# Conditioned attention over 128 sequences: the setup work is cut into pieces among the first sequences, v's weight gets a maximum of its own, and all five engines get new orders

## The chip, the cores and the metric

The program runs on one core of a Trainium2 chip. The metric is the time of one execution on the device, in microseconds (us). The engines are PE (TensorE, the matrix multiplier), DVE (VectorE), ACT (ScalarE), POOL (GpSimd) and SP (SyncE, which here only issues transfers). Each works through its own list of instructions in order, and an instruction that waits for a semaphore holds up all that stand behind it on its engine.

## The reference

For each of 128 sequences x of 128 tokens by 512 features:

```python
xn = layer_norm(x, norm_g, norm_b)
q = (xn @ Wq + bq); k = (xn @ Wk + bk); v = (xn @ Wv + bv)     # 16 heads of 32
q = softmax(q, axis=-1)            # over the 32 features of a head
k = softmax(k, axis=1)             # over the tokens
ctx = einsum('bnhd,bnhl->bhdl', k, v)
y = einsum('bnhd,bhdl->bnhl', q, ctx)
emb_out = silu(cond) @ emb_W + emb_b
scale, shift = split(emb_out, 2)
h = layer_norm(y, sn_g, sn_b) * (1 + scale) + shift
out = x + cond * (silu(h) @ out_W + out_b)
```

## The kernel before

Every big product is made of three 16-bit products: each operand is split into a high half (`_hi`) and a low rest (`_lo`), and `three` (L290) multiplies hi by hi, hi by lo and lo by hi. So that the halves keep their precision, each weight is first scaled by the largest sum of its absolute values, and the three sums are brought together over the 128 partitions by one `partition_all_reduce` on POOL (L771), which writes the factors of q, k and v at once. The weight of v takes part with its largest absolute entry (L572).

All work is written in slots. In slot n an engine issues one block for each stage of the pipeline, each block for another sequence. For sequence b the stages are: `xin` is loaded; DVE takes its statistics (`xst`, `xmv`, `xve`), POOL raises the variance to the power -1/2 (`xrs`), DVE makes `xnm`, ACT normalizes (`ps_x`) and rounds to the high half, DVE makes the low half (x16), SP turns both (`xT`). PE then projects v, k and q into `ps_v`, `ps_k`, `ps_q`. For k: the maximum over tokens (`ps_s`, L753), two small steps to the exponent's bias (`knb`), the exponentials on ACT, the low half on DVE (`k16`), the turn `kT`. For q: `q32`, the maximum of each head (`qmx`), the difference `qd` on POOL, exponentials and high half on ACT (`qe`, `qh`), sums and low half on DVE (`qsum` L750, `ql` L657), the turn `qT`. Then `ctx` on PE into `ps_cy`, masked (`maskr` on POOL, `ctx32`) and split (`c_hi` ACT, `c_lo` POOL L808); y on PE into the same bank; y's normalization (`yrs` on POOL, `yhat` on ACT); its turn on PE (`ps_yT`, L357, here called yT); the affine step on ACT (`u`, which reads the tables `tabs`), the tanh (`th`), the product `s32` (DVE), `s_hi` (ACT), `s_lo` (POOL L828); the output product o into `ps_o`; and `o1` (DVE), `o2` and the sum with the residual (POOL, L839), and the store.

In slot n PE issues: yT(n-3), q(n-1), v(n), y(n-2), k(n), o(n-3), ctx(n-1). Each of these waits for the bank that it writes to be read empty.

The setup stands in whole functions that `slots` calls ahead of a slot: `{-1: turn_vectors, 0: biases, 1: embed}` on PE, `{-1: vectors, 0: first_weights, 1: out_factor, 2: bounds, 3: tables}` on DVE, `{0: reduce_weights, 1: reduce_out, 2: reduce_bounds, 3: tables}` on POOL. POOL's setup has three partition_all_reduce: of the weights' maxima (`wmax`), of the output weight's sum (`omax`, L776), of a bound on h (`bnd`, L782). `tables` needs `bnd`, `u` needs `tables`, and `s_lo` and o come behind `u`.

In the trace a tile that lies over another bears the latter's name: th is shown as `w_v` and `s32` and the output tile as `w_q`, the masks and ctx32 as `w_k`, o1 and o2 as `w_o`, gate and yhat as `embw`.

Of the kernel before, what the change touches and what calls it, by code (L numbers as in the profile page):

```python
# [31 lines left out]
P = 128  # L32
# [25 lines left out]
def cond_attention(nc, x, cond, norm_g, norm_b, Wq, bq, Wk, bk, Wv, bv, emb_W, emb_b, sn_g, sn_b,  # L58
                   out_W, out_b, out):
    with ExitStack() as ctx:  # L60
# [112 lines left out]
        in_rows, in_bias, in_emb, in_cond = (sem(f"in_{k}") for k in ("rows", "bias", "emb", "cond"))  # L173
        pool_zero, pool_const, mask_zero, mask_set = (sem(k) for k in ("pool_zero", "pool_const", "mask_zero", "mask_set"))
        cols_ps, cols_rdy, bias_ps, bias_rdy = (sem(k) for k in ("cols_ps", "cols_rdy", "bias_ps", "bias_rdy"))
        wsum_rdy, wmax1_rdy, wmax_rdy, fac_link, gw_rdy, whi_rdy, split_rdy = (sem(k) for k in ("wsum_rdy", "wmax1_rdy", "wmax_rdy", "fac_link", "gw_rdy", "whi_rdy", "split_rdy"))
# [34 lines left out]
        def slots(one, before):  # L211

            for n in range(FIRST, LAST):
                if n in before:
                    before[n]()
                one(n)

        KEYS = "kvq"

        @block.sync  # L220
        def _(sp):
            def load_w(key, w):
                sp.dma_start(w32[key][:, :, :], w.rearrange("(k p) n -> p k n", p=P)).then_inc(in_w[key], 16)

            def load_weights():
                sp.dma_start(cond_sb[:, :], cond).then_inc(in_cond, 16)
                for c in range(KC):
                    sp.dma_start(w32["k"][:, c, :], Wk[c * P:(c + 1) * P, :]).then_inc(in_w["k"], 16)
                load_w("v", Wv)
                load_w("q", Wq)  # L230

            def load_biases():
                for k, vec in (("v", bv), ("q", bq), ("o", out_b)):
                    sp.dma_start(bias[k][:, :], vec.partition_broadcast(P)).then_inc(in_bias, 16)

            def load_rest():
                sp.dma_start(embw[:, :, :], emb_W.rearrange("(k p) n -> p k n", p=P)).then_inc(in_emb, 16)
                load_w("o", out_W)

            def one(n):  # L240
                for b in each(n - 5):
                    if b >= 4:
                        sp.wait_ge(o3_rdy, b - 3)
                    else:
                        sp.wait_ge(wsum_rdy, 2)
                    sp.dma_start(xres[:, b % 4, :], x[b]).then_inc(xres_in[b % 4], 16)
                for b in each(n - 2):
                    sp.wait_ge(ql_rdy, b + 1)
                    if b >= 2:
                        sp.wait_ge(y_ps, b - 1)  # L250
                    sp.dma_start_transpose(qT[:, b % 2, :, :], q16[:, b % 2, :, :].rearrange("p l d -> p (l d)")).then_inc(qT_in[b % 2], 16)
                for b in each(n - 2):
                    if b >= 4:
                        sp.wait_ge(o2_rdy, b - 3)
                    else:
                        sp.wait_ge(emb_ps, 2)
                    sp.dma_start(gate[:, b % 4, :], cond[b].partition_broadcast(P)).then_inc(gate_in[b % 4], 16)
                for b in each(n + 5):
                    if b >= 4:
                        sp.wait_ge(xhat_rdy, b - 3)  # L260
                    sp.dma_start(xin[:, b % 4, :], x[b]).then_inc(x_in[b % 4], 16)
                for b in each(n - 6):
                    sp.wait_ge(o3_rdy, b + 1)
                    sp.dma_start(out[b], ot[:, b % 2, :]).then_inc(out_done[b % 2], 16)
                for b in each(n + 1):
# [5 lines left out]
                    sp.dma_start_transpose(xT[:, b % NXT, :, :], x16[:, b % 2, :, :].rearrange("p l d -> p (l d)")).then_inc(xT_in[b % 2], 16)  # L271
                for b in each(n - 1):
# [5 lines left out]
            slots(one, {-3: load_weights, -1: load_biases, 0: load_rest})  # L278
# [5 lines left out]
        def _(pe):  # L284
# [15 lines left out]
            def biases():  # L300

# [6 lines left out]
                pe.wait_ge(in_w["k"], 16 * KC)  # L308
# [4 lines left out]
                mm.then_inc(bias_ps, 1)  # L313
                for key, dst in (("v", ps_yT), ("q", ps_o)):
                    pe.wait_ge(in_w[key], 16)
                    for c in range(KC):
                        mm = pe.matmul(dst[:, :, :], nb_rep[:, c, :], w32[key][:, c, :], start=(c == 0), stop=(c == KC - 1))
                    mm.then_inc(bias_ps, 1)

            def embed():  # L320

                pe.wait_ge(in_emb, 16)
                pe.wait_ge(bias_rdy, 3)
                pe.wait_ge(cs_rdy, 1)
                for half, dst in enumerate((ps_yT, ps_o)):
                    for d in range(KC):
                        for c in range(KC):
                            at = half * D + d * P
                            mm = pe.matmul(dst[:, d, :], embw[:, c, at:at + P], cs[:, c, :], start=(c == 0), stop=(c == KC - 1))
                    mm.then_inc(emb_ps, 1)  # L330
# [18 lines left out]
            def one(n):  # L349
                for b in each(n - 3):  # L350
                    pe.wait_ge(yhat_rdy, b + 1)
                    if b >= 1:
                        pe.wait_ge(s_rdy, b)
                    else:
                        pe.wait_ge(gam_rdy, 1)
                    for d in range(KC):
                        mm = pe.transpose(ps_yT[:, d, :], yhat[:, b % 2, d * P:(d + 1) * P], ident[:, :])  # L357
                    mm.then_inc(yT_ps, 1)
                for b in each(n - 1):
                    if b >= 1:  # L360
                        pe.wait_ge(qsum_rdy, b)
                    token_proj(b, "q", ps_q, ql_rdy, q_ps)
# [10 lines left out]
                for b in each(n):  # L373
# [9 lines left out]
                    mm.then_inc(k_ps, 1)  # L383
                for b in each(n - 3):
# [7 lines left out]
                for b in each(n - 1):  # L392
# [8 lines left out]
                    mm.then_inc(ctx_ps, 1)  # L401

            slots(one, {-1: turn_vectors, 0: biases, 1: embed})


        @block.scalar
        def _(act):
# [4 lines left out]
            def weight_sum(key, at, count):  # L412

                act.wait_ge(in_w[key], count)
                if key == "q":
                    act.wait_ge(wsum_rdy, 1)
                nc.scalar.activation(xres[:, :, :], w32[key][:, :, :], ACT.Abs,
                                     accum_out=wmax1[:, at:at + 1]).then_inc(wsum_rdy, 1)

            def split_hi():  # L420

                act.wait_ge(gw_rdy, 1)
                for k, key in enumerate(KEYS):
                    for c in range(KC):
                        nc.scalar.activation(w_hi[key][:, c, :], w32[key][:, c, :], ACT.Identity,
                                             scale=gw[:, k, c:c + 1]).then_inc(whi_rdy, 1)

            def first_weights():
                act.wait_ge(cu_rdy, 1)
                nc.scalar.activation(ct[:, :, :], cu[:, :, :], ACT.Tanh).then_inc(ct_rdy, 1)  # L430
                weight_sum("q", 0, 16)
                split_hi()

            def out_weights():

                act.wait_ge(split_rdy, 1)
                act.wait_ge(bias_ps, 1)
                act.wait_ge(in_w["o"], 16)
                nc.scalar.activation(w32["k"][:, :, :], w32["o"][:, :, :], ACT.Abs, accum_out=osum[:, :]).then_inc(osum_rdy, 1)
                gains()  # L440
                split_out()
# [15 lines left out]
            def split_out():  # L457

                act.wait_ge(o_fac_rdy, 1)
                for c in range(KC):  # L460
                    nc.scalar.activation(w32["o"][:, c, :], w32["o"][:, c, :], ACT.Identity, scale=o_fac[:, 0:1]).then_inc(oscale_rdy, 1)  # L461
                for c in range(KC):
                    act.wait_ge(oscale_rdy, c + 1)
                    nc.scalar.activation(w_hi["o"][:, c, :], w32["o"][:, c, :], ACT.Copy).then_inc(ohi_rdy, 1)

            def one(n):
                for b in each(n - 1):
                    act.wait_ge(knb_rdy, b + 1)
# [5 lines left out]
                    e.then_inc(ek_rdy, 1)  # L474
                for b in each(n - 2):
                    act.wait_ge(ctx_rdy, b + 1)
# [3 lines left out]
                for b in each(n - 1):  # L480
                    act.wait_ge(ek_rdy, b + 1)
                    if b >= 2:
                        act.wait_ge(kT_in[b % 2], 16 * (b // 2))
                    nc.scalar.activation(k16[:, b % 2, 0, :], ps_k[:, :, :], ACT.Copy, scale=P_SCALE).then_inc(kh_rdy, 1)
                for b in each(n - 3):
# [7 lines left out]
                for b in each(n - 3):  # L493
# [5 lines left out]
                for b in each(n - 3):  # L499
# [4 lines left out]
                for b in each(n - 1):  # L504
                    act.wait_ge(qd_rdy, b + 1)
                    nc.scalar.activation(ps_q[:, :, :].rearrange("p c (h d) -> p (c h) d", d=DH), qd[:, b % 2, :, :], ACT.Exp).then_inc(qe_rdy, 1)
# [362 lines left out]
```

## Time and profile before

| | |
|---|---|
| time, median of 3 runs | 1657.13 us (1654.94 to 1659.14) |
| the profiled execution | 1659.09 us, of which its span from the first to the last instruction is 1657.3 us |
| PE busy | 1606.8 us, 97% of the span |
| DVE, ACT, POOL busy | 1361.4 (82%), 1207.3 (73%), 1162.2 us (70%) |
| chain that ended last | PE 94%, issue 2%, DVE 2%, POOL 1%, ACT 1% |
| mean granted TensorE clock | 0.987 of full speed |

A high share of PE in the chain that ended last says that over most of the span PE follows upon itself. The time that the chain spends elsewhere is the part in which PE waits, and the slices of the profile place it: the first two and the last one are the ones that are less full, and there the granted clock is below full speed too.

### The profile page before, as it was taken

The page shows a single profiled execution, that of the slowest core. Times are in us where ns is not written, and L with a number is a line of the kernel's source. Part 1 is how long each engine was busy: PE and PEld are TensorE (multiplying, and loading weights), DVE is VectorE, ACT ScalarE, POOL GpSimd, SP SyncE. Part 2 cuts the span into 40 slices and gives each one's busy share as a digit, 9 for nine tenths or more (in the row PEclk, how much of TensorE's full clock was granted, in tenths as well). Part 3 has the DMA queues.
Part 4 walks back from the last instruction along what each step waited for, and adds up shares of the span by engine and source line. Part 5 has one row for each costly group of instructions (what it writes and reads, how often), then busy time and mean ns, then how long its engine had stood idle before and what let it go on. Part 6 is the DMA issues. An engine that isn't in the chain of part 4 may idle for free.

```text
span 1657.3 us, 41962 instructions
## 1 busy us (share of the span) xinstructions
PE 1606.8 (97%) x14453; PEld 1047.2 (63%) x14453; DVE 1361.4 (82%) x3129; ACT 1207.3 (73%) x2853; POOL 1162.2 (70%) x1174
## 2 busy tenths in 40 slices
PE   7599999999999999999999999999999999999994
PEld 5366666666666666666666666666666666666662
DVE  5488888888888888888888888888888888888883
ACT  5477777777777777777777777777777777777773
POOL 0367777777777777777777777777777777777774
PEclk9799999999999999999999999999999999999998
DMA  7257767678677676677767767667677677776653
GB/s 235 45 109 158 155 143 158 148 151 153 149 160 150 145 161 143 159 154 143 159 147 153 159 142 158 150 145 159 146 159 152 144 160 145 157 157 142 147 122 95
DMA packets 482762, 244.99 MB, mean 148 GB/s; under 512 B 413916, under 2 KB 413944, under 8 KB 482552
## 3 DMA queue, kind: packets, MB, share of 16 engines
q1 hardware_dynamic: 482496, 242.30, 68.4%
q8 instruction: 116, 1.90, 0.5%
q14 instruction: 94, 0.77, 0.2%
q10 hardware_dynamic: 56, 0.01, 0.0%
HBM read 108.02 MB, written 33.55 MB: 85 GB/s over the span
## 4 chain that ended last, share of the span: by engine, by line
PE 94%; issue 2%; DVE 2%; POOL 1%; ACT 1%; DMA 0%; SPq 0%; POOLq 0%
PE ps_k L290 21%; PE ps_o L290 20%; PE ps_q L290 20%; PE ps_v L290 20%; PE ps_cy L290 10%; PE ps_yT L357 3%; DMA w_v<-in_L_cond_Wv_dram 0%; POOL w_o L805 0%; POOL s_lo L828 0%; DVE w_lo_k L593 0%; DVE w_lo_v L593 0%; ACT w_o L461 0%; POOL w_q L839 0%; POOL c_lo L808 0%; DVE wmax L572 0%
## 5 line engine op out<-in xcount | busy, mean ns | idle before, releaser
L290 PE MATMUL ps_k<-xT,w_hi_k 128*128 128x128 f16 x4096 | 361.4, 220 | 8.1 <-DVE k L712 8.1
L290 PE MATMUL ps_k<-xT,w_lo_k 128*128 128x128 f16 x2048 | 353.9, 220 | 0.0
L290 PE MATMUL ps_q<-w_hi_q,xT 128*128 128x512 f16 x1024 | 327.9, 382 | 4.9 <-DVE q L657 4.9
L290 PE MATMUL ps_v<-w_hi_v,xT 128*128 128x512 f16 x1024 | 325.4, 379 | 1.6 <-DVE w_lo_v L593 1.6
L290 PEld LDWEIGHTS ps_k<-xT,w_hi_k 128*128 128x128 f16 x4096 | 317.9, 99 | 8.8 <-issue 8.5
L805 POOL TENSOR_TENSOR w_o<-w_o,embw 128x512 f32<-128x512 f32 x128 | 162.8, 1272 | 167.1 <-DVE w_o L671 167.1
L818 POOL TENSOR_TENSOR qd<-q,qmx 128x512 f32<-128x512 f32 x128 | 134.1, 1047 | 167.5 <-DVE qmx L704 167.5
L503 ACT ACTIVATE s_hi<-w_q 128x512 f16<-128x512 f32 x128 | 80.6, 630 | 214.6 <-DVE w_q L718 214.6
L472 ACT ACTIVATE ps_k<-ps_k,knb,qk_fac 128x128 f32<-128x128 f32 x512 | 219.1, 428 | 8.4 <-DVE knb L666 8.2
L290 PE MATMUL ps_o<-w_hi_o,s_hi 128*128 128x512 f16 x512 | 195.9, 383 | 11.3 <-POOL s_lo L828 11.3
L290 PEld LDWEIGHTS ps_k<-xT,w_lo_k 128*128 128x128 f16 x2048 | 202.0, 99 | 0.0
L290 PE MATMUL ps_o<-w_lo_o,s_hi 128*128 128x512 f16 x512 | 196.0, 383 | 0.0
L290 PE MATMUL ps_o<-w_hi_o,s_lo 128*128 128x512 f16 x512 | 195.9, 383 | 0.0
L290 PE MATMUL ps_q<-w_lo_q,xT 128*128 128x512 f16 x512 | 195.5, 382 | 0.0
L290 PE MATMUL ps_v<-w_lo_v,xT 128*128 128x512 f16 x512 | 194.0, 379 | 0.0
L490 ACT ACTIVATE ps_yT<-ps_yT,tabs 128x128 f32<-128x128 f32 x512 | 191.2, 458 | 3.0 <-PE ps_yT L357 3.0
L290 PEld LDWEIGHTS ps_v<-w_hi_v,xT 128*128 128x128 f16 x1024 | 100.3, 98 | 123.2 <-DVE w_lo_v L593 2.4
L527 ACT ACTIVATE embw<-y,ynm,yrs 128x512 f32<-128x512 f32 x128 | 104.1, 813 | 93.2 <-DVE ynm L654 93.2
L290 PEld LDWEIGHTS ps_q<-w_hi_q,xT 128*128 128x128 f16 x1024 | 100.8, 98 | 112.4 <-issue 8.0
L808 POOL TENSOR_TENSOR c_lo<-w_k,c_hi 128x512 f16<-128x512 f32 x128 | 147.7, 1154 | 29.9 <-ACT c_hi L479 22.6
L700 DVE SCALAR_TENSOR_TENSOR q<-ps_q,qk_fac,bias_q 128x512 f32<-128x512 f32 x128 | 96.1, 751 | 81.6 <-PE ps_q L290 81.6
L839 POOL TENSOR_TENSOR w_q<-w_o,xres 128x512 f32<-128x512 f32 x128 | 162.0, 1266 | 0.0
(134 smaller groups left out, 3887.5 us busy)
## 6 DMA issues: line engine op xcount, KB each, us to landing
xin<-in_x_dram SPq DMA_DIRECT2D x128, 256.0 KB, 4.4
embw<-in_cond_dram SPq DMA_DIRECT2D x128, 256.0 KB, 4.3
xres<-in_x_dram SPq DMA_DIRECT2D x128, 256.0 KB, 3.0
out_dram<-w_q SPq DMA_DIRECT2D x128, 256.0 KB, 4.6
xT<-x SPq DMA_TRANSPOSE x128, 5.0
embw<-in_L_cond_emb_W_dram SPq DMA_DIRECT2D x1, 2048.0 KB, 10.9
kT<-k SPq DMA_TRANSPOSE x128, 3.1
qT<-q SPq DMA_TRANSPOSE x128, 3.1
```

What stands on the lines that cost most here:

```text
L290: mm = pe.matmul(out_ap, lhsT, rhs, start=(at == 0), stop=(at == total - 1))
L357: mm = pe.transpose(ps_yT[:, d, :], yhat[:, b % 2, d * P:(d + 1) * P], ident[:, :])
L472: e = nc.scalar.activation(ps_k[:, d, :], ps_k[:, d, :], ACT.Exp, bias=knb[:, b % 2, d:d + 1], scale=qk_fac[:, 1:2], accum_out=ksum[:, b % ...
L490: u = nc.scalar.activation(ps_yT[:, c, :], ps_yT[:, c, :], ACT.Identity, bias=tabs[:, b, T_B + c:T_B + c + 1], scale=tabs[:, b, T_G + c:T_ ...
L503: nc.scalar.activation(s_hi[:, b % 2, :, :], s32[:, b % 2, :, :], ACT.Copy).then_inc(sh_rdy, 1)
L527: nc.scalar.activation(yhat[:, b % 2, :], y32[:, b % 2, :, :], ACT.Identity, bias=ynm[:, b % 2, :], scale=yrs[:, b % 2, :]).then_inc(yhat_ ...
L700: stt(q32[:, b % 2, :, :], ps_q[:, :, :].rearrange("p c (h d) -> p (c h) d", d=DH), qk_fac[:, 0:1], bias["q"][:, :].rearrange("p (h d) -> ...
L805: tt(o2[:, b % 2, :], o1[:, b % 2, :], gate[:, b % 4, :], ALU.mult).then_inc(o2_rdy, 1)
L808: tt(c_lo[:, b % 2, :, :], ctx32[:, b % 2, :, :], c_hi[:, b % 2, :, :], ALU.subtract).then_inc(cl_rdy, 1)
L818: tt(qd[:, b % 2, :, :], q32[:, b % 2, :, :], qmx[:, b % 2, :, :].to_broadcast([P, H, DH]), ALU.subtract).then_inc(qd_rdy, 1)
L839: tt(ot[:, b % 2, :], o2[:, b % 2, :], xres[:, b % 4, :], ALU.add).then_inc(o3_rdy, 1)
```

## The change

The whole functions are cut into blocks (`once(n + j)`: one time, in a slot of its own), and these stand among the blocks of the first sequences. The partition_all_reduce of the weights becomes two: one of v's maximum together with that of norm_g (columns 2 and 3 of `wmax1`), early, and one of k's and q's sums, later. Each weight has its own factors, and its low half is made in four separate blocks. On SP the first load is now `cond`, then Wv, Wk, bv, the first x and Wq; the weight of k is one transfer instead of four. Within a slot all five engines have a new order; PE's is v(n), y(n-2), k(n), o(n-3), ctx(n-1), q(n), yT(n-2).

```diff
-            def reduce_weights():
-
-                pool.wait_ge(wsum_rdy, 2)
-                pool.wait_ge(wmax1_rdy, 1)
-                nc.gpsimd.partition_all_reduce(wmax[:, :], wmax1[:, :], P, RMAX).then_inc(wmax_rdy, 1)
+            def reduce_weights(keys, first, end):
+
+                for key in keys:
+                    pool.wait_ge(wsum_rdy[key], 1)
+                nc.gpsimd.partition_all_reduce(wmax[:, first:end], wmax1[:, first:end], P, RMAX).then_inc(wmax_rdy[keys], 1)
...
+                for b in once(n + 1):
+                    reduce_weights("kq", 0, 2)
...
+                for b in once(n):
+                    reduce_out()
+                for b in once(n + 7):
+                    reduce_weights("v", 2, 4)
...
+                for b in once(n - 1):
+                    reduce_bounds()
...
-            slots(one, {0: reduce_weights, 1: reduce_out, 2: reduce_bounds, 3: tables})
+            slots(one)
...
+            def factors(key):
+
+                at, k = "qkv".index(key), KEYS.index(key)
+                dve.wait_ge(wmax_rdy["v"], 1)
+                if key != "v":
+                    dve.wait_ge(wmax_rdy["kq"], 1)
+                link(fac_link, ts(wmax[:, at:at + 1], wmax[:, at:at + 1], wmax[:, 3:4], TINY, ALU.mult, ALU.max))
+                link(fac_link, nc.vector.reciprocal(wfac[:, at:at + 1], wmax[:, at:at + 1]))
+                ts(gw[:, k, :], cols[:, R_NG:R_NG + KC], wfac[:, at:at + 1], W_MAX, ALU.mult, ALU.mult).then_inc(gw_rdy[key], 1)
+                ts(qk_fac[:, at:at + 1], wmax[:, at:at + 1], 1.0 / (W_MAX * X_SCALE), None, ALU.mult).then_inc(fac_link, 1)
...
+                for b in once(n + 6):
+                    load_w("v", Wv)
...
+                for b in each(n):
+                    if b >= 1:
+                        pe.wait_ge(qsum_rdy, b)
+                    token_proj(b, "q", ps_q, ql_rdy, q_ps)
+                for b in each(n - 2):
+                    pe.wait_ge(yhat_rdy, b + 1)
```

On POOL, the head of the program before: the statistics of two sequences come first (`xrs`), then the one reduction of the weights. An `ISA` row ahead of a reduction, or ahead of the next ordinary operation behind one, is the change of the engine's program.

```order
L765 AFFINE_SELECT ident<-ident 128x128
L813 TENSOR_TENSOR xrs<-xve,minus_half 128x1 x2
L771 ISA
L771 ISA wmax<-wmax 128x4
L813 ISA
L813 TENSOR_TENSOR xrs<-xve,minus_half 128x1
L842 TENSOR_TENSOR v_lo<-v,v_hi 128x512
L776 ISA
L776 ISA omax<-osum 128x1
L813 ISA
L813 TENSOR_TENSOR xrs<-xve,minus_half 128x1
L818 TENSOR_TENSOR qd<-q,qmx 128x512
```

The same place in the changed program:

```order
L893 AFFINE_SELECT ident<-ident 128x128
L899 ISA
L899 ISA wmax<-wmax 128x2
L949 ISA
L949 TENSOR_TENSOR xrs<-xve,minus_half 128x1 x2
L899 ISA
L899 ISA wmax<-wmax 128x2
L949 ISA
L949 TENSOR_TENSOR xrs<-xve,minus_half 128x1 x2
L904 ISA
L904 ISA omax<-osum 128x1
L965 ISA
```

The reduction for v now stands ahead of the first `xrs`, that for k and q behind the second, and there are four reductions with their `ISA` rows where there were three.

On DVE, the factors and low halves before stand in one piece, all three weights together:

```order
L579 TENSOR_SCALAR wmax<-wmax 128x4
L580 RECIPROCAL wfac<-wmax 128x4
L583 TENSOR_SCALAR gw<-cols,wfac 128x4 x3
L585 TENSOR_SCALAR qk_fac<-wmax 128x4
L593 SCALAR_TENSOR_TENSOR w_lo_k<-w_k,gw,w_hi_k 128x512 x4
L593 SCALAR_TENSOR_TENSOR w_lo_v<-w_v,gw,w_hi_v 128x512 x4
L593 SCALAR_TENSOR_TENSOR w_lo_q<-w_q,gw,w_hi_q 128x512 x4
```

In the changed program, from the last but one of the steps on sequence 1's x (`xnm` here is that of sequence 1):

```order
L829 TENSOR_SCALAR xnm<-xmv,xrs 128x1
L649 TENSOR_SCALAR wmax<-wmax 128x1
L650 RECIPROCAL wfac<-wmax 128x1
L651 TENSOR_SCALAR gw<-cols,wfac 128x4
L652 TENSOR_SCALAR qk_fac<-wmax 128x1
L649 TENSOR_SCALAR wmax<-wmax 128x1
L650 RECIPROCAL wfac<-wmax 128x1
L651 TENSOR_SCALAR gw<-cols,wfac 128x4
L652 TENSOR_SCALAR qk_fac<-wmax 128x1
L661 SCALAR_TENSOR_TENSOR w_lo_v<-w_v,gw,w_hi_v 128x512
L661 SCALAR_TENSOR_TENSOR w_lo_k<-w_k,gw,w_hi_k 128x512
L879 TENSOR_SCALAR xve<-xmv 128x1
```

Only the first quarter of v's low half stands ahead of the factors of k and q; the second stands here behind them, and the other two further down.

On PE, at the end of ctx in an early slot before, yT stands ahead of q:

```order
L290 MATMUL ps_cy<-v_hi,kT 128x128
L357 MATMUL ps_yT<-ident,embw 128x128 x4
L290 MATMUL ps_q<-w_hi_q,xT 128x512
L290 MATMUL ps_q<-w_lo_q,xT 128x512
L290 MATMUL ps_q<-w_hi_q,xT 128x512 x2
```

and in the changed program behind it, right ahead of v:

```order
L313 MATMUL ps_q<-w_hi_q,xT 128x512 x2
L313 MATMUL ps_q<-w_lo_q,xT 128x512
L313 MATMUL ps_q<-w_hi_q,xT 128x512
L442 MATMUL ps_yT<-ident,embw 128x128 x4
L313 MATMUL ps_v<-w_hi_v,xT 128x512
```

So q moved ahead of yT by one place in the cycle ctx, yT, q, v; the rest of the cycle stands as it was.

## Rows read from the trace of the kernel before

**Rows 1.** Busy time by stretch (x: instructions), then granted clock, DMA share, GB/s.

```profile
27.03:103.19 76.16, 55.43 (x432) 39.33 (x433) 44.16 (x105) 37.87 (x90) 29.43 (x36) 0.82 0.33 62
103.19:115.42 12.23, 12.23 (x113) 7.98 (x112) 10.43 (x24) 9.24 (x23) 7.80 (x9) 1.00 0.70 135
```

**Rows 2.** Chain that ended last, head: start, us, what.

```profile
86.47 1.11 PE ps_yT L357 x4
...
91.13 2.59 PE ps_v L290 x12
...
103.36 2.59 PE ps_v L290 x12
```

**Rows 3.** The same chain near the end: parts of a whole period, and v127.

```profile
1595.83 2.59 PE ps_v L290 x12
1598.42 0.67 PE ps_cy L290 x12
1599.09 2.68 PE ps_k L290 x48
1601.77 2.59 PE ps_o L290 x12
...
1608.06 2.59 PE ps_v L290 x12
```

**Rows 4.** POOL in order of time: start, us, operation, [idle before <- what ended it].

```profile
19.41 0.39 POOL L771 PARTITION_ALL_REDUCE wmax<-wmax  x1 [9.67 <-issue]
...
36.98 1.17 POOL L842 TENSOR_TENSOR v_lo<-v,v_hi 128x512 f16<-128x512 f32 x1 [1.70 <-ACT v_hi L522]
44.06 0.38 POOL L776 PARTITION_ALL_REDUCE omax<-osum  x1 [5.92 <-issue]
51.49 0.59 POOL L813 TENSOR_TENSOR xrs<-xve,minus_half 128x1 f32<-128x1 f32 x1 [7.05 <-issue]
...
56.77 4.94 POOL L797 TENSOR_TENSOR w_lo_o<-w_o,w_hi_o 128x512 f16<-128x512 f32 x4
67.52 0.72 POOL L782 PARTITION_ALL_REDUCE bnd<-bnd  x1 [5.80 <-ACT c_hi L479]
75.50 1.14 POOL L808 TENSOR_TENSOR c_lo<-w_k,c_hi 128x512 f16<-128x512 f32 x1 [7.26 <-issue]
...
88.20 0.45 POOL L790 TENSOR_TENSOR tabs<-bet,rscale 128x128 f32<-128x128 f32 x1
```

**Rows 5.** ACT and DVE in order of time, the weights' maxima and low halves.

```profile
8.80 1.91 ACT L417 ACTIVATE xres<-w_k 128x2048 f32<-128x2048 f32 x1 [1.86 <-DMA w_k<-in_L_cond_Wk_dram]
...
16.57 0.19 ACT L417 ACTIVATION_READ_ACCUMULATOR xres<-w_q 128x1 f32 x1
...
12.05 2.29 DVE L572 TENSOR_REDUCE wmax<-w_v 128x1 f32<-128x2048 f32 x1 [1.12 <-DMA w_v<-in_L_cond_Wv_dram]
...
24.24 2.74 DVE L593 SCALAR_TENSOR_TENSOR w_lo_v<-w_v,gw,w_hi_v 128x512 f16<-128x512 f32 x4
```

**Rows 6.** DVE in order of time, the steps from k's maximum to q's low half.

```profile
1613.82 0.68 DVE L750 TENSOR_REDUCE qsum<-ps_q 128x16 f32<-128x512 f32 x1
1614.42 0.69 DVE L753 TENSOR_REDUCE ps_s<-ps_k 128x4 f32<-128x512 f32 x1
...
1615.13 0.68 DVE L657 SCALAR_TENSOR_TENSOR q<-ps_q,q 128x512 f16<-128x512 f32 x1
1615.73 0.22 DVE L661 SCALAR_TENSOR_TENSOR ps_s<-ps_s,qk_fac,bk_col 128x4 f32<-128x4 f32 x1
1615.99 0.16 DVE L666 SCALAR_TENSOR_TENSOR knb<-ps_s,bk_col 128x4 f32<-128x4 f32 x1
```

**Rows 7.** ACT and POOL in the drain, last sequence.

```profile
1640.91 1.48 ACT L490 ACTIVATE ps_yT<-ps_yT,tabs 128x128 f32<-128x128 f32 x4 [2.97 <-PE ps_yT L357]
...
1644.56 1.15 POOL L828 TENSOR_TENSOR s_lo<-w_q,s_hi 128x512 f16<-128x512 f32 x1 [2.00 <-ACT s_hi L503]
...
1652.31 2.48 POOL L839 TENSOR_TENSOR w_q<-w_o,xres 128x512 f32<-128x512 f32 x2
```

More of the change, by code:

```diff
@@ L244, in one @@
                     else:
-                        sp.wait_ge(wsum_rdy, 2)
+                        sp.wait_ge(wsum_rdy["k"], 1)
+                        sp.wait_ge(wsum_rdy["q"], 1)
                     sp.dma_start(xres[:, b % 4, :], x[b]).then_inc(xres_in[b % 4], 16)
[L247 to L265, printed above, removed]
+                for b in once(n + 8):
+                    load_cond()
+                for b in once(n - 4):
+                    load_bias("o", out_b)
+                for b in each(n):
                     sp.wait_ge(xl_rdy, b + 1)
@@ L349, in one @@
             def one(n):
[L350 to L362, printed above, removed]
+                for b in once(n):
+                    token_bias("q", ps_o)
+                for b in once(n):
+                    embed(0, ps_yT)
                 for b in each(n):
@@ L401, in one @@
                     mm.then_inc(ctx_ps, 1)
-            slots(one, {-1: turn_vectors, 0: biases, 1: embed})
+                for b in each(n):
+                    if b >= 1:
+                        pe.wait_ge(qsum_rdy, b)
+                    token_proj(b, "q", ps_q, ql_rdy, q_ps)
+                for b in each(n - 2):
+                    pe.wait_ge(yhat_rdy, b + 1)
+                    if b >= 1:
+                        pe.wait_ge(s_rdy, b)
+                    else:
+                        pe.wait_ge(gam_rdy, 1)
+                    for d in range(KC):
+                        mm = pe.transpose(ps_yT[:, d, :], yhat[:, b % 2, d * P:(d + 1) * P], ident[:, :])
+                    mm.then_inc(yT_ps, 1)
+            slots(one)
         @block.scalar
@@ new lines, in one @@
+                for b in each(n - 1):
+                    act.wait_ge(qd_rdy, b + 1)
+                    nc.scalar.activation(ps_q[:, :, :].rearrange("p c (h d) -> p (c h) d", d=DH), qd[:, b % 2, :, :], ACT.Exp).then_inc(qe_rdy, 1)
+                for b in each(n + 2):
+                    act.wait_ge(xhat_rdy, b + 1)
+                    if b >= 2:
+                        act.wait_ge(xT_in[b % 2], 16 * (b // 2))
+                    nc.scalar.activation(x16[:, b % 2, 0, :], ps_x[:, :, :], ACT.Copy).then_inc(xh_rdy, 1)
@@ new lines, in one @@
+                for b in once(n + 1):
+                    split_hi("k")
+                for b in once(n + 1):
+                    split_hi("q")
+                for b in each(n - 1):
+                    act.wait_ge(qe_rdy, b + 1)
+                    if b >= 2:
+                        act.wait_ge(qT_in[b % 2], 16 * (b // 2))
+                    nc.scalar.activation(q16[:, b % 2, 0, :], ps_q[:, :, :], ACT.Copy, scale=P_SCALE).then_inc(qh_rdy, 1)
+                for b in once(n - 1):
+                    split_out(1)
@@ L468, in one @@
+                for b in each(n):
                     act.wait_ge(knb_rdy, b + 1)
@@ L479, in one @@
                     nc.scalar.activation(c_hi[:, b % 2, :, :], ctx32[:, b % 2, :, :], ACT.Copy).then_inc(ch_rdy, 1)
[L480 to L485, printed above, removed]
+                for b in each(n - 2):
                     if b == 0:
@@ L492, in one @@
                     u.then_inc(u_rdy, 1)
-                for b in each(n - 3):
+                for b in once(n):
+                    split_out(0)
+                for b in each(n - 2):
                     act.wait_ge(u_rdy, b + 1)
@@ L535, in _ @@
-            slots(one, {-1: lambda: weight_sum("k", 1, 16 * KC), 0: first_weights, 1: out_weights})
+                for b in once(n + 1):
+                    gains()
+                for b in once(n + 3):
+                    weight_sum("q", 0)
+                for b in once(n + 2):
+                    split_hi("v")
+                for b in once(n + 6):
+                    cond_tanh()
+                for b in once(n - 1):
+                    split_out(2)
+            slots(one)
         @block.vector
```

516 lines of the change are left out of this document (306 added, 210 removed).

## The prediction, written before the changed kernel ran

> **What bounds the kernel now.** I read three views in turn. The first is the table of stretches. In a period of the steady state PE is busy 12.23 us of 12.23, at a granted clock of 1.00, so there PE is the bound and nothing else costs anything; in the 76.16 us ahead of v4 (v of sequence 4) it is busy for 55.43, at a mean clock of 0.82 [rows 1]. The second is the chain that ended last. Near the end it runs along PE without a gap: v 2.59, y 0.67, k 2.68, o 2.59, then ctx, q and yT, and v of sequence 127 starts at 1608.06 [rows 3]. From v4 at 103.36 [rows 2] that is 1504.70 us over 123 sequences, 12.233 each, the period of the table once more. The change takes no matrix product away, so this part can't become shorter; it can only become longer, if a new order makes PE wait. What can be won lies in the head, up to v4, and in the drain, from v127 to the end of the span: 1657.3 − 1608.06 = 49.24 us.
>
> The third view is POOL in order of time, since the chain's head waits for it. POOL loses time around each reduction: 5.92 us with no work ahead of `omax`, 7.05 behind it, 5.80 ahead of `bnd`, 7.26 behind it [rows 4]. These are the changes of its program. A reduction thus costs 5.92 + 0.38 = 6.3 us until its result is there, and 7.05 more until POOL's next ordinary operation starts. The statistics, differences and low halves that PE needs stand behind them. `bnd` ends at 68.24, `c_lo` comes only at 75.50, the last table ends at 88.65 [rows 4]; yT0 stands at 86.47, v3 at 91.13, v4 at 103.36 [rows 2].
>
> **The change, part by part: the head.** I follow POOL from reduction to reduction.
>
> (1) *v's maximum.* In the trace Wk landed at 8.80 and Wv at 12.05 [rows 5], 1 MB in 3.25 us. Ahead of Wk stood 0.75 MB (two x and `cond`), ahead of Wv there now stands `cond` alone: half a megabyte less, 1.6 us, so Wv lands at 7.2. With DVE's own work ahead of it I take 7.5; the maximum takes 2.29 [rows 5] and ends at 9.8.
>
> (2) *The reduction for v.* POOL has nothing before it but constants, so its program is loaded by then. From the end of the last sum to the end of the reduction it took 16.76 to 19.80, 3.04 us [rows 4, 5]: it ends at 12.85. This is the added round trip: POOL's way back, 7.05, now stands ahead of the first `xrs`, which comes at 19.9. With the steps of two sequences' statistics, the second at 0.59 [rows 4] and DVE between them, POOL is free at 21.5.
>
> (3) *The reduction for k and q* ends at 21.5 + 6.3 = 27.8, where the one for all weights ended at 19.80. Then DVE has eight small steps (0.16 to 0.22 each [rows 6]), 1.7 us, and five quarters of low halves at 2.74/4 = 0.69 [rows 5], 3.4 us. v0 starts at 32.9, against 27.03 [rows 1]: **6 us lost**.
>
> (4) *omax.* It stands behind `xrs` of sequence 3, which stands behind DVE's copy of v0. v0 takes 2.59 at full clock and twice that at the half level; with 4 us for it, and 2 for copy and statistics, POOL is free at 39.0. omax ends at 45.3 (before 44.44), the way back at 52.35 (before 51.49). The 6 us have shrunk to 0.9, since the first x's were waiting in any case.
>
> (5) *To bnd.* POOL has ten operations until then: six of `v_lo`'s size (two `qd`, two `v_lo`, `maskr`, `c_lo`; 1.14 to 1.17 each), three quarters of the output weight's low half (4.94/4 = 1.235) and one `xrs` of 0.59 [rows 4]: 11.3 us, with a little waiting 11.6. The load for bnd starts at 63.95 (before 67.52 − 5.80 = 61.72). 5.80 + 0.72 + 7.26 = 13.78 brings POOL back at 77.75, 2.25 later than before.
>
> (6) *What PE has done by then* is the gain. Before, `c_lo` of sequence 0 and so y0 came behind the way back, at 75.50. Now `c_lo`(0) stands ahead of bnd, and y0, k2, ctx1 and q2 are done under the load. When POOL is back, `yrs`(0) comes first (0.59), then DVE 0.2 and ACT 0.8: yT0 at 79.4 (before 86.47), v3 at 79.9 (before 91.13).
>
> (7) *To v4.* POOL then has `maskr`(1), eight table steps at 0.45, an `xrs` and `c_lo`(1): 1.1 + 3.6 + 0.6 + 1.1, to 84.5. y1 follows, k3 (2.68) to 87.2. o0 waits for `s_lo`(0), which has 1.24 + 1.17 + 1.15 of POOL behind `c_lo`(1): 87.8. o0 2.59, ctx2 0.67, q3 2.59 (as v), yT1 0.44: v4 at 94.1. Against 103.36 the head is **9.2 us** shorter.
>
> A rule of the Trainium skill bears on (2) to (5). Rows 4 price the two directions differently, 5.80 and 5.92 into the reduction, 7.05 and 7.26 out of it, and I take each as measured. The Trainium skill, "GPSIMD Engine Reference", section "Instruction dispatch", says that the first call to freshly loaded code on POOL pays about 6 us (5.95 measured) that no instruction shows. By it the added reduction costs a round trip of about 12 us, which speaks against this change; on the way in the trace agrees (5.92, 5.80), on the way out it is 1.1 to 1.3 longer. An estimate by the page's figure on all three ways back would end the head 3.4 us earlier, at 1643.8 us.
>
> **The steady order.** Each wait of a slot has to be met by new distances. With v at 0, PE's slot is y to 3.26, k to 5.94, o to 8.53, ctx to 9.20, q to 11.79, yT to 12.23. Two margins become small. q of the next sequence overwrites `ps_q`, so it waits for `ql`, the low half of the present one, and DVE puts the k steps ahead of `qsum` and `ql`: from the end of k PE has o and ctx, 3.26 us, and DVE needs 0.69 + 0.22 + 0.16 + 0.68 + 0.68 = 2.43 [rows 6], with signals 2.6: 0.65 left. o waits for `s_lo`: from yT there are v, y and k, 5.94 us, and `u` to the end of `s_lo` took 1640.91 to 1645.71, 4.80 [rows 7], with signals 5.0: 0.9 left. `yhat`, on the other hand, gets one q (2.59) more. I cost the order at nothing; what hides it are these 3.26 and 5.94 us of PE.
>
> **The drain.** The stages after v127 follow in the same sequence. POOL's sum with the residual is two instructions in 2.48 us [rows 7], and that of 126 no longer stands between `o2` and the output of 127: one of 1.24 at most. Bounds 0 and 1.24; I take **0.85**, nearer to the row, since `s_lo` now waits longer.
>
> **The sum.** 9.2 + 0.85 = 10 us. The profiled execution of 1659.09 becomes 1649.1; the median of the runs is 1.96 less, 1657.13, so the time is **1647**.
>
> **Bounds.** The program load for the k and q reduction falls where x and weights still land. The only one that did so before left POOL idle for 9.67 ahead of `wmax` [rows 4], of which waiting for q's sum is a part: between 5.80 and 9.67, up to 3.8 more than I took. The way back after an early reduction is hidden in the trace; in the same proportion (9.67/5.92) it would be 11.9, 4.8 more; downwards it could lie in the shadow of the first statistics, up to 6 us (3) less. I take the values of the undisturbed rows.
>
> **The rivals.**
> *The gain is lost to the early loads.* If both loads of (2) and (3) take their upper bound, everything up to omax is 3.8 + 4.8 = 8.6 later, and the chain has no slack behind `omax`: 1647 + 8.6 = 1655.6; half of it gives 1651. For it speaks the 9.67; against it that waiting for the sum until 16.76 explains 7 of these. The change then does not do what it says.
> *Slower: q waits for ql in every slot.* The place is `ql`(n−1) ahead of q(n), with a margin of 0.65. Whatever the steps on DVE take beyond it is paid 124 times: 0.08 us cancels the gain of 10, 0.2 us gives 1647 + 24.8 = 1672. For it speaks that DVE is 82% busy and that k's maximum must find it free at the moment k ends; against it that the hand-laid slot closes, with 0.4 us of DVE idle ahead of that maximum.
> *More than forecast.* If the way back after v's reduction is hidden, v0 starts near 27 and omax up to 6 earlier: 1641; with shorter ways back, under 1640. Against it stands that no ordinary operation of POOL in the rows follows a reduction in less than 7.05.
>
> **How the numbers follow.** The forecast, 1640 to 1652 with 1647 in the middle of the working: 0.60. Lost to the loads, 1651 to 1658: 0.20. q waits, over 1662: 0.12. More than forecast, under 1640: 0.08. The range has to leave out no more than 2 in 10: the 0.12, and half of the 0.08, so 1638 to 1658. A measurement of this kernel tells 0.3% from no change, about 5 us. Faster by more than that (under 1652): 0.60, 0.08 and a tenth of the second case, 0.70. Within it: the rest of that case, 0.17. Slower: 0.12 and a little, 0.13.
>
> **What would show it.** In the changed profile: first `xrs` near 19.9, v0 near 33, omax near 45, the operation behind it near 52.3, bnd near 69.8 and `yrs`(0) near 77.8, yT0 near 79.4 and v4 near 94; periods of 12.23 with PE busy throughout; 48.4 from v127 to the end. It is wrong if the period is longer, with PE idle ahead of q (waiting for DVE) or ahead of o (for POOL); or if the first ways back are far from 7; or if y0 still comes behind bnd.

## The result, and the profile after

| | median | runs | range |
|---|---|---|---|
| before | 1656.34 us | 9 | 1654.38 to 1659.14 |
| changed | 1652.85 us | 9 | 1651.87 to 1656.81 |

The ratio is 0.9978, with a 95% interval of 0.9969 to 0.9988: 3.5 us faster, where 10 were forecast. A second set of runs on another chip gave 1653.77 against 1658.17, ratio 0.9970 (0.9958 to 0.9981), 4.4 us. The sign held, and the mechanism in the main; the size was a third of the forecast, though the time lies in the stated range.

The profiled execution of the changed kernel took 1651.87 us, with a span of 1649.7. Its stretches, as in [rows 1], ahead of v4, one period behind it, and from v127 to the end:

```profile
33.68:97.37 63.69, 51.91 (x400) 31.70 (x401) 42.23 (x99) 36.59 (x85) 27.87 (x34) 0.83 0.35 72
97.37:109.60 12.23, 12.23 (x115) 8.01 (x112) 10.02 (x25) 9.20 (x22) 8.27 (x10) 1.00 0.74 134
1601.25:1649.70 48.45, 28.64 (x194) 15.38 (x191) 20.11 (x42) 20.21 (x44) 27.62 (x26) 0.86 0.39 89
```

v0 stands at 33.68 (27.03 before), v4 at 97.37 (103.19). PE still fills the period. From v4 to v127 there are 1503.88 us, 12.2266 for each sequence; before it was 12.2333.

POOL of the changed kernel in order of time, as in [rows 4]:

```profile
11.15 0.38 POOL L899 PARTITION_ALL_REDUCE wmax<-wmax  x1 [9.40 <-DVE wmax L636]
20.40 0.59 POOL L949 TENSOR_TENSOR xrs<-xve,minus_half 128x1 f32<-128x1 f32 x1 [8.88 <-issue]
...
28.41 0.37 POOL L899 PARTITION_ALL_REDUCE wmax<-wmax  x1 [6.38 <-issue]
36.55 0.77 POOL L949 TENSOR_TENSOR xrs<-xve,minus_half 128x1 f32<-128x1 f32 x1 [7.77 <-issue]
39.77 0.99 POOL L949 TENSOR_TENSOR xrs<-xve,minus_half 128x1 f32<-128x1 f32 x1 [2.45 <-DVE xve L879]
46.96 0.38 POOL L904 PARTITION_ALL_REDUCE omax<-osum  x1 [6.19 <-issue]
54.77 1.04 POOL L965 TENSOR_TENSOR qd<-q,qmx 128x512 f32<-128x512 f32 x1 [7.44 <-issue]
...
61.69 1.16 POOL L952 TENSOR_TENSOR c_lo<-w_k,c_hi 128x512 f16<-128x512 f32 x1 [0.99 <-ACT c_hi L563]
...
65.00 1.05 POOL L965 TENSOR_TENSOR qd<-q,qmx 128x512 f32<-128x512 f32 x1 [0.87 <-DVE qmx L836]
66.00 1.69 POOL L971 TENSOR_TENSOR v_lo<-v,v_hi 128x512 f16<-128x512 f32 x1
73.61 0.72 POOL L909 PARTITION_ALL_REDUCE bnd<-bnd  x1 [5.92 <-issue]
81.07 0.59 POOL L978 TENSOR_TENSOR yrs<-yve,minus_half 128x1 f32<-128x1 f32 x1 [6.74 <-issue]
```

The stations that the prediction named stand there in its order. `c_lo` of sequence 0 (61.69) now stands ahead of `bnd`, and `yrs` right behind the way back. The chain that ended last of the changed kernel, where it passes the turns and v3, v4:

```profile
82.81 1.03 PE ps_yT L442 x4
83.84 3.90 PE ps_v L313 x12
...
97.53 2.59 PE ps_v L313 x12
```

Against [rows 2], yT0 moved from 86.47 to 82.81 and v4 from 103.36 to 97.53. The chain counts a block from the end of the one ahead of it, so its v4 lies 0.16 us behind the first instruction of the block, which the stretches go by.

### The profile page after: what moved, and what is told of

The parts are those of the page before. It is cut to its first block, busy times and chain, and to the rows that moved or that the text cites. A ratio compares the mean times of both kernels' runs of the same rounds, so it can differ in the third digit from the quotient of the medians.

```text
span 1649.7 us, 41987 instructions
## 1 busy us (share of the span) xinstructions
PE 1605.6 (97%) x14453; PEld 1046.3 (63%) x14453; DVE 1309.0 (79%) x3135; ACT 1202.8 (73%) x2853; POOL 1166.3 (71%) x1175
## 4 chain that ended last, share of the span: by engine, by line
PE 94%; issue 3%; POOL 1%; DVE 1%; ACT 0%; DMA 0%; ACTq 0%; POOLq 0%; DVEq 0%
PE ps_k L313 20%; PE ps_v L313 20%; PE ps_q L313 20%; PE ps_o L313 20%; PE ps_cy L313 10%; PE ps_yT L442 3%; PE ps_yT L346 0%; DMA rows<-in_L_cond_emb_b_dram 0%; PE ps_cy L337 0%; POOL w_o L932 0%; POOL w_q L942 0%; POOL s_lo L968 0%; DVE w_lo_v L661 0%; POOL qd L965 0%; ACTq L452 0%
## 5 line engine op out<-in xcount | busy, mean ns | idle before, releaser
L313 PE MATMUL ps_k<-xT,w_hi_k 128*128 128x128 f16 x4096 | 356.8, 219 | 0.0
L313 PE MATMUL ps_k<-xT,w_lo_k 128*128 128x128 f16 x2048 | 349.6, 219 | 0.0
L968 POOL TENSOR_TENSOR s_lo<-w_q,s_hi 128x512 f16<-128x512 f32 x128 | 148.5, 1160 | 194.3 <-ACT s_hi L584 194.3
L845 DVE SCALAR_TENSOR_TENSOR w_q<-w_v,ps_yT 128x512 f32<-128x512 f32 x128 | 88.0, 688 | 153.8 <-ACT w_v L578 153.8
L978 POOL TENSOR_TENSOR yrs<-yve,minus_half 128x1 f32<-128x1 f32 x128 | 70.3, 549 | 151.1 <-DVE yve L746 144.3
```

The costliest lines, as they stand in the source:

```text
L313: mm = pe.matmul(out_ap, lhsT, rhs, start=(at == 0), stop=(at == total - 1))
L845: stt(s32[:, b % 2, :, :], th[:, b % 2, :, :], 1.0, ps_yT[:, :, :], ALU.add, ALU.mult).then_inc(s_rdy, 1)
L968: tt(s_lo[:, b % 2, :, :], s32[:, b % 2, :, :], s_hi[:, b % 2, :, :], ALU.subtract).then_inc(sl_rdy, 1)
L978: tt(yrs[:, b % 2, :], yve[:, b % 2, :], minus_half[:, :], ALU.pow).then_inc(yrs_rdy, 1)
```

## The experiments

**e1 and e2: both kernels once more.**

> The kernel before, unchanged, profiled a second time. Theory: executions of one kernel differ in the head, where POOL changes its program; the shown execution of before (1659.09) had a late head. A second profile then has v4 between 99 and 103 us, the same period of 12.233 us and the same drain of 49.3 us to 0.3. Rival: the head is the same to 0.5 us (v4 at 103.2) and the executions differ behind it, in the period, the drain or outside the span.

> The changed kernel, unchanged, profiled a second time. Theory: its head varies too, v4 between 97 and 101 us, with the period 12.227 and the drain 48.5 as in the first profile; the median gain over before stays near 3.5 us. Rival: head, period and drain are the same to 0.5 us, and the 3.7 us by which the pair of profiles shows more than the medians lie outside the span.

Nothing is edited. The first stretch is that ahead of v4, the second that from v127 on; first the kernel before:

```profile
25.31:101.71 76.40, 55.12 (x432) 39.07 (x433) 44.23 (x105) 37.88 (x90) 29.49 (x36) 0.82 0.35 70
1606.42:1658.33 51.91, 31.08 (x193) 16.05 (x191) 21.06 (x43) 18.69 (x41) 26.08 (x24) 0.80 0.36 94
```

and the changed kernel:

```profile
33.85:98.21 64.36, 51.34 (x401) 31.39 (x401) 42.23 (x99) 36.61 (x85) 28.14 (x34) 0.84 0.34 75
1602.09:1651.60 49.51, 30.28 (x194) 16.08 (x191) 20.20 (x42) 20.22 (x44) 27.65 (x26) 0.80 0.38 89
```

For comparison the drain of the first profile of before:

```profile
1607.90:1657.30 49.40, 28.59 (x193) 15.32 (x191) 21.04 (x43) 18.68 (x41) 26.04 (x24) 0.85 0.38 97
```

Where the time of each pair of profiles went (times of v4, v127 and the end from these rows and [rows 1]; "outside" is the execution's time less its span):

| | forecast | first pair | second pair |
|---|---|---|---|
| head, to v4 | 9.2 | 103.19 − 97.37 = 5.82 | 101.71 − 98.21 = 3.50 |
| v4 to v127 | 0 | 1504.71 − 1503.88 = 0.83 | 1504.71 − 1503.88 = 0.83 |
| drain | 0.85 | 49.40 − 48.45 = 0.95 | 51.91 − 49.51 = 2.40 |
| outside the span | 0 | 1.79 − 2.17 = −0.38 | 1.80 − 2.17 = −0.37 |
| sum | 10 | 7.22 | 6.36 |
| difference of the medians | | 3.5 | 4.4 |

Both theories hold in part: of each the period and the head came out as the theory has them, the drain did not, and outside the span, where a rival looked, the two executions of a kernel agree to 0.01 us. Executions of before differ in the head by 1.5 us (v4 at 103.19 and 101.71), those of the changed kernel by 0.8, but also in the drain, by 2.5 and 1.1: the longer drains are those in which the granted clock was 0.80 instead of 0.85 or 0.86, and PE was busy 2.5 and 1.6 us longer in them (31.08 against 28.59, 30.28 against 28.64). Both profiled executions of before happen to be late ones, 2.75 and 1.96 us over their medians; those of the changed kernel lie 0.98 under and at theirs. That is why the pairs show 7.2 and 6.4 and the medians 3.5 and 4.4. A single profile of each can't say what a gain of this size is.

**e3: the added reduction undone.**

> The changed kernel with v's maximum put back into the one reduction of all four columns, at the place of that of k and q; v's factors, high and low halves come behind it. Theory (the added reduction costs a round trip of POOL that the first statistics and so all behind them wait for): the first statistics come about 2 us earlier (near 18 us) and the remaining reduction 2 to 3 us earlier, omax and v4 follow by 1 to 3 us, and the time is 1 to 3 us under the changed kernel, though v's factors lie later. Rival (the separate reduction lets v's weight be split in the shadow, and pays): v0 comes 2 to 4 us later than 33.7, and the time is 1 to 4 us over the changed kernel.

POOL's part of the edit; on DVE and ACT the blocks of v's factors and halves move behind the reduction:

```diff
                 for b in once(n + 1):
-                    reduce_weights("kq", 0, 2)
+                    reduce_weights("vkq", 0, 4)
...
-                for b in once(n + 7):
-                    reduce_weights("v", 2, 4)
```

1655.15 us, against 1653.77 of e2: 1.4 more (ratio to before 0.9983, 0.9973 to 0.9992). POOL of e3:

```profile
26.66 0.39 POOL L897 PARTITION_ALL_REDUCE wmax<-wmax  x1 [6.04 <-issue]
34.93 0.59 POOL L947 TENSOR_TENSOR xrs<-xve,minus_half 128x1 f32<-128x1 f32 x1 [7.88 <-issue]
...
48.05 0.38 POOL L902 PARTITION_ALL_REDUCE omax<-osum  x1 [5.82 <-issue]
```

The remaining reduction did end 1.9 us earlier (27.05, against 28.58 + 0.37 = 28.95 in e2), as the theory wants, but v0 came 1.2 later (35.02 against 33.85), omax 1.4 and v4 1.1 (99.35 against 98.21). v's factors, high and low halves, which the separate reduction lets DVE and ACT do ahead of k's and q's, now stand on the path: from the end of the reduction to v0 it takes 7.97 us instead of 4.90. So the round trip is real, but the trace has the separate reduction slightly better than none; by sign the rival is right, by less than it said at v0. The 1.4 us of the medians alone would not settle it, since the intervals of the two ratios overlap.

**e4: the bound's reduction ahead of c_lo(0).**

> The changed kernel with one block of POOL moved: the reduction of the bound stands ahead of c_lo of sequence 0, as in the kernel before, instead of behind the differences and low halves of sequences 0 and 1. Theory (the gain of the head is that y0, k2, ctx1 and q2 are done under the load for bnd): y0 comes behind the way back, at 77 to 79 us, v4 is 5 to 9 us later and the time 5 to 9 us over the changed kernel, so over before too. Rival (the gain comes from the other moves, and PE has enough to do either way): v4 and the time within 1.5 us of the changed kernel.

```diff
+                for b in once(n - 1):
+                    reduce_bounds()
                 for b in each(n - 1):
                     pool.wait_ge(ch_rdy, b + 1)
                     tt(c_lo[:, b % 2, :, :], ctx32[:, b % 2, :, :], c_hi[:, b % 2, :, :], ALU.subtract).then_inc(cl_rdy, 1)
...
-                for b in once(n - 1):
-                    reduce_bounds()
```

1658.94 us (0.9997 of before, 0.9987 to 1.0007): 5.2 more than e2, and the whole gain is gone. PE of e4, y0 and yT0 with PE's idle time ahead in brackets:

```profile
79.14 0.27 PE L313 MATMUL ps_cy<-c_hi,qT 128*128 128x128 f16 x1 [11.70 <-issue]
...
90.85 0.66 PE L442 MATMUL ps_yT<-ident,embw 128*128 128x128 f32 x4 [0.21 <-ACT embw L555]
```

PE stands 11.70 us still ahead of y0, yT0 is 8 us late, v4 comes at 104.42, 6.2 later than in e2. The term of the prediction that y0, k2, ctx1 and q2 are done under the load for `bnd` is shown: with the block in its old place nothing of the gain is left.

**e5, e6, e7: reductions without POOL.** PE and DVE can make the same maximum: a diagonal matrix that holds the column (made on DVE, for the sums of k, q and the output weight on ACT), times a matrix of ones, puts the whole column on every partition, and DVE takes the maximum along the row.

```diff
-                nc.gpsimd.partition_all_reduce(wmax[:, first:end], wmax1[:, first:end], P, RMAX).then_inc(wmax_rdy[keys], 1)
...
+                ts(diag[2], ident[:, :], wmax1[:, 2:3], None, ALU.mult)
...
+                    mm = pe.matmul(ps_r[:, j, :], ones[:, :], diag[first + j], start=True, stop=True)
...
+                    nc.vector.tensor_reduce(wmax[:, 2:4], ps_r[:, :, :], AX.X, ALU.max).then_inc(wmax_rdy["v"], 1)
```

> The changed kernel with all four reductions over the partitions taken from POOL: the column is spread over a diagonal (identity times the column), PE multiplies it by ones, which puts the whole column on every partition, and DVE takes the maximum along the row; for the bound a turn and a maximum come first. The orders stay. Theory (POOL's changes of program set the head): POOL has no idle stretch of 6 to 9 us left, omax is there about 10 us earlier, v4 starts between 78 and 88 us (97.4 and 98.2 in the two profiles of the changed kernel), the period stays 12.227, and the time is 9 to 18 us under the changed kernel. Rival (PE's and ACT's own setup work bounds the head just behind POOL): v4 between 93 and 97, the time 1 to 5 us under.

> The changed kernel with the added reduction alone, that of v's maximum and norm_g, made by PE and DVE instead of POOL; the other three stay on POOL. Theory (the added round trip is paid as the prediction has it: some 2 to 3 us at the reduction of k and q, since the first statistics wait for its way back, of which less reaches omax): the reduction of k and q ends 2 to 3 us earlier, v0 starts near 31, omax and v4 come 1 to 3 us earlier and the time is 1 to 3 us less. Rival (v's reduction is in the shadow of the loads): time and v4 within 0.7 us of the changed kernel.

> The changed kernel with the bound's reduction alone made by PE and DVE; the other three stay on POOL. Theory (behind the load for bnd POOL's yrs of sequence 0 is what PE waits for, so the round trip is paid by what PE has not got to do meanwhile): yT0 comes 4 to 9 us earlier than 82.8, v4 4 to 9 us earlier, the time 4 to 9 us less. Rival (q2, which ended at 79.1, and its chain bound v3 anyway): v4 and the time less than 3.5 us better.

| | reductions made by PE | time | ratio to before | v0 | v4 |
|---|---|---|---|---|---|
| e2 | none | 1653.77 | 0.9970 (0.9958 to 0.9981) | 33.85 | 98.21 |
| e6 | v | 1651.19 | 0.9956 (0.9940 to 0.9972) | 32.09 | 96.51 |
| e7 | bound | 1647.72 | 0.9935 (0.9917 to 0.9952) | 35.08 | 92.60 |
| e5 | all four | 1633.02 | 0.9848 (0.9826 to 0.9869) | 29.12 | 77.94 |

The median of before was 1658.17 both beside e2 and beside e5 to e7. In e6 the reduction of k and q ended at 27.18 instead of 28.95, and 1.7 us of it reach v4 (0.9 against the first profile): the price of the added round trip, as its theory has it. In e7 v4 is 5.6 us earlier and the time 6.1 us less, as its theory has them, but yT0, at 79.83, is only 2.8 earlier than in e2, under the 4 that the theory wants: q2 now holds it, as the rival says. The rest is won behind it. The chain at v3, of e2 and then of e7:

```profile
83.74 5.00 PE ps_v L313 x12
...
80.53 2.59 PE ps_v L316 x12
```

In e2 PE pauses for 4.54 us ahead of yT0, and the granted clock in v3 is then half (0.50). In e7 it goes on from q2 without a pause, and POOL's `c_lo`(1), for which y1 waits, is done at 81.24, before v3 ends (87.45 in e2). So from v3 to v4 it takes 12.23 us instead of 14.68.

e5 is 25 us under before and 20.8 under e2, more than its theory said. Its stretch from v0 to v4:

```profile
29.12:77.94 48.82, 44.90 (x406) 30.20 (x407) 42.72 (x102) 36.97 (x86) 25.97 (x31) 0.97 0.52 104
```

PE is idle for 3.9 us of this stretch instead of 11.8 (63.69 − 51.91), and the granted clock is 0.97 instead of 0.83: without the pauses PE's own instructions are shorter too, 44.90 us busy instead of 51.91. That second part neither theory nor rival had.

**e8: one step of PE's order alone, in the kernel before.**

> The kernel before with one step of PE's order alone: the turn yT stands behind q and right ahead of v, as in the changed kernel. Theory (the shorter period of the changed kernel, 12.2266 against 12.2333 us, is this one step): the period is 12.2266, the head as before to 1 us, and the time 0.8 us less than before, within what the runs can tell. Rival (the period follows from another part, such as the order on other engines or the merged transfers): the period stays 12.2333.

```diff
+                for b in each(n - 1):
+                    if b >= 1:
+                        pe.wait_ge(qsum_rdy, b)
+                    token_proj(b, "q", ps_q, ql_rdy, q_ps)
                 for b in each(n - 3):
                     pe.wait_ge(yhat_rdy, b + 1)
```

v4 stands at 103.74 and v127 at 1607.62, a period of 12.2266 us; the time is 1656.98 (0.9993, 0.9982 to 1.0005), which by itself can't be told from no change. The 0.83 us between v4 and v127 are this step: with the turn behind q and ahead of v a slot is 6.7 ns shorter than with it between ctx and q.

**e9: the kernel before without POOL's reductions.**

> The kernel before, in its own orders, with its three reductions made by PE and DVE as in e5 (identity times the column, product with ones, maximum along the row). Theory (what the change's orders can win is hidden behind POOL's changes of program in both kernels): v4 comes 10 to 16 us earlier than 101.7 to 103.2, the period stays 12.233, the time is 10 to 16 us under before; against it e5 (1633.0, v4 77.9) is then 8 to 14 us faster, so that the orders and blocks of the change are worth two or three times the 3.5 to 4.4 us that they bring with POOL's reductions. Rival (the reductions were all that held either kernel): the time is within 3 us of e5.

The edit is that of e5, in before's own blocks. 1652.46 us against 1656.98 (0.9972, 0.9963 to 0.9981): 4.5 us, less than the theory's 10, and 19.4 over e5, where the rival wanted at most 3. v0 is no earlier than in before (28.13, against 27.03 and 25.31), and v4, at 96.59, 5.1 to 6.6 earlier. POOL of e9:

```profile
10.04 0.55 POOL L850 TENSOR_TENSOR xrs<-xve,minus_half 128x1 f32<-128x1 f32 x1 [4.79 <-DVE xve L742]
35.51 0.55 POOL L850 TENSOR_TENSOR xrs<-xve,minus_half 128x1 f32<-128x1 f32 x1 [24.91 <-DVE xve L742]
```

It is free and waits 24.91 us for DVE, which has the weights' steps of all three keys in one piece; the low halves alone hold DVE from 22.43 to 30.46. So taking the reductions from POOL brings the old order 4.5 us and the new one 20.8 (1653.77 − 1633.02): the change takes away what else held the head, and POOL's program changes become its bound. Without them the rest of the change is worth some 19 to 21 us (1652.46 − 1633.02, or by the two ratios to before, 0.9972 and 0.9848). Which of its moves bring that was not tried one by one.

**e10: emb_W held back, and with it what stands behind it on SP.**

> The changed kernel with the load of emb_W (2 MB) held until POOL's first statistics are done; everything behind embed comes later for it, so only the stretch up to the first statistics is compared. Theory (POOL's way back is longer in the head because loads of weights and x share the transfers with the program): the way back behind the first reduction, 8.88 and 8.21 us in two profiles, falls under 7.8. Rival (it is longer for another reason): it stays between 8.0 and 9.2.

```diff
+                sp.wait_ge(xrs_rdy, 1)
                 sp.dma_start(embw[:, :, :], emb_W.rearrange("(k p) n -> p k n", p=P)).then_inc(in_emb, 16)
```

POOL of e10 (its time, 1656.42, is not compared, since embed comes late):

```profile
12.31 0.37 POOL L900 PARTITION_ALL_REDUCE wmax<-wmax  x1 [10.57 <-issue]
19.58 0.59 POOL L950 TENSOR_TENSOR xrs<-xve,minus_half 128x1 f32<-128x1 f32 x1 [6.90 <-issue]
...
33.58 0.37 POOL L900 PARTITION_ALL_REDUCE wmax<-wmax  x1 [11.33 <-issue]
40.69 1.14 POOL L950 TENSOR_TENSOR xrs<-xve,minus_half 128x1 f32<-128x1 f32 x1 [6.74 <-issue]
```

SP issues in order, so the loads behind emb_W wait too (that of bq goes out at 20.62 instead of 5.86), and the DMA share from 15 to 20 us is 0.00, where it was 1.02 in the changed kernel. The way back behind the first reduction is 6.90 instead of 8.88 and 8.21. The way into the next one, on which emb_W and then out_W now land (DMA share 0.91 from 25 to 30 us and 1.11 from 30 to 35), is 11.33 instead of 6.38 and 6.34. In this profile a change of POOL's program is slower while large loads land: the theory holds, and the price moves to wherever the load is.

## Why the prediction was off, by its own steps

The sum of 10 was mis-sized in its first term, the head of 9.2, which measured 5.8 and 3.5. Of the 6.5 us between 10 and the medians' 3.5, 2.8 lie within the first pair of profiles, where the changed kernel's v4 came 3.3 later than worked out and the period gave back 0.83; the other 3.7 are what the two profiled executions lie off their medians (2.75 over, 0.98 under).

| step | forecast | first profile | e2 |
|---|---|---|---|
| (1) v's maximum ends | 9.8 | 11.01 | 11.12 |
| (2) reduction for v ends | 12.85 | 11.53 | 12.49 |
| (2) first `xrs` | 19.9 | 20.40 | 20.70 |
| (3) reduction for k and q ends | 27.8 | 28.78 | 28.95 |
| (3) v0 | 32.9 | 33.68 | 33.85 |
| (4) omax ends | 45.3 | 47.34 | 47.06 |
| (4) behind its way back | 52.35 | 54.77 | 54.02 |
| (5) load for bnd starts | 63.95 | 67.69 | 66.67 |
| (6) `yrs`(0) | 77.75 | 81.07 | 80.89 |
| (6) yT0 | 79.4 | 82.81 | 82.62 |
| (7) v4 | 94.1 | 97.37 | 98.21 |

(1) and (2) have errors that nearly cancel, which is luck. DVE began v's maximum at 8.73, not at 7.5, so it ended 1.2 later than forecast; but the reduction ended 0.52 us behind it in the first profile and 1.37 in e2, not 3.04, so it came before the forecast. The way back was taken at the undisturbed 7.05; it was 8.88 and 8.21, and e10 shows why. This is the first of the rivals, "lost to the early loads", at 1.2 to 1.8 us instead of its bound of 4.8; the way into the reduction of k and q, for which it allowed 3.8 more, was 6.38, 0.5 more than taken. So the time lies among this rival's 1651 to 1658 too, but its loads explain only a part of the miss. (3) held to 0.2 us: from the end of this reduction to v0 it took 4.90, against 5.1.

(4) missed by 2.0 and 1.8. In the first profile 0.8 of it came from v0's start and 1.0 from v0, which took 5.00 us up to the first product of k, nearly all at half clock (granted 0.53), where I had taken 4 between the two clock levels; in e2 it took 4.28, so the middle value lies within what executions show. The load took 6.19 and 6.47 where 5.92 was taken.

(5) missed by another 1.3. I had added up POOL's ten operations with 0.3 us of waiting; it took 12.92 us (54.77 to 67.69) where 11.6 were forecast, and 12.65 in e2. The rows show two waits, 0.99 for ACT and 0.87 for DVE, and a `v_lo` of 1.69 instead of 1.14. Behind that, `bnd`'s load to `yrs` took 13.38 and 14.22 against 13.78. That the gain is the work under the load for `bnd`, (6), is shown by e4.

(7) held in the first profile, 16.3 us from `yrs` to v4, and as far as y1 by its own path: y1 starts at 87.74, 0.11 behind the end of POOL's `c_lo`(1). Behind it o0 followed k3 and not `s_lo`(0), which was done at 90.88, 0.2 before o0. The terms of (7) as written add up to 94.6, not 94.1, so 0.5 of the agreement is luck. In e2 it took 17.3: behind PE's pause v3 ran at half clock, ended after `c_lo`(1), and y1 came only at 88.57. The prediction priced the clock for v0 alone and put this term at nothing; it cost nothing in the first execution, where the wait for `c_lo`(1) hid it, and 1.0 in the second.

The comparison itself failed as well, by the 3.7 us above. The prediction set the changed kernel's head against that of the one profiled execution of before, and took its distance to the median, 1.96 us, off the sum as if the changed kernel shared it. It is a matter of the execution: the second profile has the head 1.5 us shorter and the drain 2.5 longer. In the 41 runs of before that belong to e1 the time goes from 1654.73, at a mean granted clock of 0.990, to 1665.25, at 0.983.

The steady order was right in substance: no wait for `ql` or `s_lo` appears in a period, so the rival "q waits for ql in every slot" did not come about. But it was not worth nothing; 0.83 us came from the turn's place (e8), which no row read from before shows. The drain's 0.85 stands beside 0.95 and 2.40, and with drains that differ by 2.5 us between two executions of one kernel its size can't be told right or wrong. Its mechanism is there: the last sum with the residual is one instruction of 1.26 us in the changed kernel, where it was two in 2.48. "More than forecast" did not come about. The 0.37 us outside the span were not foreseen; they stay open: it is 2.2 us in e4 and e10 as in the changed kernel, and 1.8 in e5 to e7 as in before.

The Trainium skill, "GPSIMD Engine Reference", section "Instruction dispatch", says that the first call to freshly loaded code pays about 6 us (5.95 measured). The ways in agree, 5.92 to 6.38 in the changed kernel; the ways back do not, 6.74 to 8.88, and the measurement decides. The prediction's estimate by this figure, 3.4 us under 1647, is 1643.6 and not 1643.8. The same page of the Trainium skill says, in its section "When to use GPSIMD", that GPSIMD is the only option for a reduction over the partitions. Here too the measurement decides: e5 makes these four maxima with PE, DVE and ACT, and is 20.8 us faster than the changed kernel.

## What to carry to other kernels

A reduction over the partitions on POOL costs the engine a change of program each way, here 12.6 to 14.6 us together, and 18.1 in e10, where large loads landed on it. Whether that is on the path depends on what else holds the head: taking the reductions from POOL was worth 4.5 us in the old order and 20.8 in the new one, so measure it again after each change of order, and try a diagonal times ones on PE instead. A pause of PE costs its own length and then what the lower clock adds behind it, so ask of each pause that a new order makes what runs next. And where a gain of some 0.5% is forecast from the head and the drain of one execution, first see how much these differ from one execution to the next.

## What the hardware showed that was not expected

- The time of a change of POOL's program depends on the traffic: into a reduction, where nothing else was waited for, 5.80 to 6.56 us in all these profiles, save for the 11.33 of e10 while emb_W and out_W land. The way back is 6.72 to 7.72 behind `omax` and `bnd`, 7.51 to 8.43 behind the reduction of k and q, and 8.21 to 9.99 behind that of v (9.99 in e7); in e10, with the loads held back, the last two are 6.74 and 6.90.
- Fewer pauses of PE pay twice: in e5 nearly the same products from v0 to v4 (406 records against 400) take 44.90 us of PE instead of 51.91, at a granted clock of 0.97 instead of 0.83.
- The place of four turns of 128 by 128 among the products changes a slot by 6.7 ns, 0.83 us over 123 slots, with PE busy throughout either way; why is not shown.
- The drains of one kernel differ by 1.1 to 2.5 us between executions, with mean granted clocks of 0.80 in the longer and 0.85 and 0.86 in the shorter.
